# Fourteen record scatters of GpSimd moved over a block boundary, from the node tables to the mixer

## What was changed

The constant `MIX_FROM` goes from 64 to 50. Scatters 50 to 63, fourteen of them, are issued in the mixer's block ahead of scatter 64, and no longer in the block of the node tables. Their number, their order and their data stay as they are.

```diff
-EARLY, NODES_FROM, MIX_FROM = 3, 14, 64
+EARLY, NODES_FROM, MIX_FROM = 3, 14, 50
 STORED_EARLY = 6
```

## What the kernel has to compute

```python
xn = _layernorm(x, axis=-1)                                  # 1250 nodes x 512
# _L0_gnn_ref(xn, edge_sh, edge_attr, edge_index, ...)
pre = irrep_linear(x, W_pre0, b_pre0, W_pre1)                # per node: the "node tables"
g = silu(concat([x0, n1], -1) @ W_g1 + b_g1) @ W_g2 + b_g2
x = irrep_linear(xg, W_nd0, b_nd0, W_nd1)
w = ssp(edge_attr @ W_f1) @ W_f2 * (ssp(s0 @ W_s1) @ W_s2)   # per edge
out = segment_sum(edge_feat, edge_dst, num_segments=1250)
...
# _L0_mix_ref(xn, ...)
dots = einsum('bhid,bhjd->bhij', q, k) * SCALE               # 8 heads of 64
out = einsum('bhij,bhjd->bhid', relu(dots), v)
out = _layernorm(out, ln_gamma, ln_beta) @ w_out + b_out
```

## The kernel as it stood

| | before |
|---|---|
| median of 3 runs | 2968.62 us (2964.15 to 2970.09) |
| profiled execution, its own time | 2976.58 us |
| span of the profile | 2974.8 us |
| busy: TensorE | 2654.2 us (89%) |
| busy: VectorE | 1746.1 us (59%) |
| busy: POOL (GpSimd) | 1540.3 us (52%) |
| busy: ScalarE | 1393.8 us (47%) |
| scatters of records (line 688) | 323, 324.7 us busy, mean 1005 ns |

### Its profile

The page is one execution under the profiler, slowest core; times in us unless marked ns, Lnnn a source line. Parts: engine busy times, 40 slices in busy tenths (PEclk is TensorE's granted clock), DMA queues, the critical chain, the costliest instruction groups (busy, mean ns, idle before and its releaser), DMA issues. The chain is left out here.

```text
span 2974.8 us, 40092 instructions
## 1 busy us (share of the span) xinstructions
PE 2654.2 (89%) x12633; PEld 1400.8 (47%) x12633; DVE 1746.1 (59%) x2675; ACT 1393.8 (47%) x3277; POOL 1540.3 (52%) x1471
## 2 busy tenths in 40 slices
PE   1699998599999999999999979999995899999956
PEld 1543333344444444444444448533332338678633
DVE  7212234599999989999989966134444523044512
ACT  1112221488888888888888841023332201255310
POOL 4777774677777777777777701257772000000033
PEclk9799999799999999999999988999997899999958
DMA  4421011777777777777777734198896200000454
GB/s 127 134 62 34 25 32 52 239 257 251 266 243 269 248 260 264 251 262 254 255 258 255 254 90 153 31 383 319 321 327 189 77 0 1 0 1 1 142 179 147
DMA packets 195560, 514.01 MB, mean 173 GB/s; under 512 B 49905, under 2 KB 72845, under 8 KB 195453
## 3 DMA queue, kind: packets, MB, share of 16 engines
q0 software_dynamic: 116176, 334.46, 34.4%
q1 hardware_dynamic: 79277, 178.15, 17.3%
HBM read 544.06 MB, written 46.97 MB: 199 GB/s over the span
## 5 line engine op out<-in xcount | busy, mean ns | idle before, releaser
L827 POOL DMA_INDIRECT edge_at_d<-table_d,edge_ids x360 | 468.3, 1301 | 166.5 <-issue 92.6
L835 POOL DMA_INDIRECT edge_at_s<-table_s,edge_ids x360 | 369.3, 1026 | 137.7 <-issue 129.7
L1005 ACT ACTIVATE edge_scaled<-edge_at_s,edge_rec 128x256 f32<-128x256 f32 x1080 | 440.1, 493 | 0.0
L918 PE MATMUL edge_sums<-edge_msg,edge_spread 128*125 128x512 f32 x720 | 387.5, 620 | 4.3 <-DVE edge_msg L1128 4.3
L688 POOL DMA_INDIRECT records<-records_rec,records_slot x323 | 324.7, 1005 | 108.3 <-issue 95.0
L2668 POOL MEMSET switch_none<- 16x128 f32 x1 | 0.2, 194 | 569.1 <-POOLq L1588 569.1
L919 PE MATMUL edge_sums<-edge_scaled,edge_spread 128*125 128x384 f32 x720 | 292.4, 488 | 0.0
L1096 DVE TENSOR_TENSOR edge_ww<-edge_wb,edge_wa_sb 128x1024 f32<-128x1024 f32 x180 | 219.6, 1220 | 33.9 <-ACT edge_wa_sb L992 33.7
L888 PE MATMUL edge_wa<-edge_out_w,edge_hidden 32*128 32x512 f32 x720 | 204.5, 641 | 17.6 <-DVE edge_ww L1096 13.3
L919 PEld LDWEIGHTS edge_sums<-edge_scaled,edge_spread 128*125 128x125 f32 x720 | 135.7, 188 | 174.9 <-issue 174.9
L892 PE MATMUL edge_wb<-edge_out_w,edge_hidden 32*128 32x512 f32 x720 | 204.5, 644 | 0.0
(11 more groups left out here) (422 smaller groups left out, 5169.0 us busy)
## 6 DMA issues: line engine op xcount, KB each, us to landing
experts_mat<-in_L_ffn_w_dram SPq DMA_DIRECT2D x54, 1024.0 KB, 8.8
ffn_mat<-in_L_ffn_w_dram SPq DMA_DIRECT2D x42, 1024.0 KB, 8.4
sw_switch<-in_L_ffn_expert_w_dram SPq DMA_DIRECT2D x16, 1024.0 KB, 9.6
edge_rec<-records SPq DMA_DIRECT2D x90, 80.0 KB
records_rec<-in_edges_dram POOLq DMA_DIRECT2D x9, 660.0 KB, 4.3
edge_at_d<-table_d,edge_ids POOLq DMA_INDIRECT x360
edge_at_s<-table_s,edge_ids POOLq DMA_INDIRECT x360
records<-records_rec,records_slot POOLq DMA_INDIRECT x323
```

The lines of the kernel that those rows point to most:

```text
L827: pool.indirect_dma_start(out=at_d[:, rd, j, :], out_offset=None, in_=table_d, in_offset=bass.IndirectOffsetOnAxis(ap=ids[:, rr, j, 0:1], ...
L835: pool.indirect_dma_start(out=at_s[:, rs, j, :], out_offset=None, in_=table_s, in_offset=bass.IndirectOffsetOnAxis(ap=ids[:, rr, j, 1:2], ...
L918: pe.matmul(sums[0:P, :], spread[:, c % 2, j, :], msg[:, c % 2, j, :], start=(j == 0), stop=False)
L1005: done = act.activation(scaled[:, c % 2, j, m, :, :], units[:, 1 + m:5:3 - m, :], ACT.Copy, scale=rec[:, c % RINGR, j, 33 + m:34 + m])
```

## On the chip

Change in run time: -0.39%.

| | before | after |
|---|---|---|
| median of 20 runs | 2973.43 us (2964.15 to 2979.13) | 2960.93 us (2952.14 to 2969.61) |
| ratio | 1 | 0.9961, 95% interval 0.9950 to 0.9972 |
| span of the profile | 2974.8 us | 2950.6 us |

The kernel is faster by 0.39%: 2973.43 x 0.0039 = 11.6 us, by the interval 8.3 to 14.9 us. The two spans differ by 24.2 us, more than the runs do.

The account below looks back on a forecast made before the run. The prediction took POOL's scatters to hold the node tables' block open and TensorE to bound the mixer, whose length stays. It summed 2968.6 - 11.3 = 2957.3 us and predicted 2957 us, range 2951 to 2964 us.

Parts of the forecast that it names:

- POOL ends the node tables' block, and taking scatters out of it moves the mixer's start: End of the node tables: POOL's scatters alone hold the block open; moving fourteen takes 17.8 us from POOL there.
- SyncE ends the block after the change, and the boundary behind it costs the same 4.5 us as behind POOL: 11.3 us: Node tables' end: SyncE's stores end the block at 123.86 us; the mixer starts at about 128.3 us, 11.3 us sooner.
- The mixer is bound by TensorE, and its work keeps its length: Mixer: TensorE is busy 140.00 us of a 140 us stretch, POOL 106.85 us beside it; the length stays.
- POOL takes 17.8 us more in the mixer, of 24.5 us of slack, and stays hidden: Mixer: POOL gets 17.8 us more work within 24.5 us of slack, ending some 6.7 us ahead of VectorE.
- If the landing of the last scatters ends the mixer, the time goes up by 6.5 us: Mixer's end: if landing already ends it, time rises 6.5 us to 2975 us; slower by over 0.2% given 0.05.

## Looking back

### Why the time came out as predicted, and which terms did not

The main cause of the gain: before, POOL's scatters alone held the block of the node tables open, 14.2 us past VectorE's last row (135.13 against 120.90 us), and no engine could begin the mixer until POOL was through. With fourteen of them moved, the mixer starts 2.24 us behind VectorE's last row, where it was 18.73 us. That is 16.5 us sooner; 3.2 us are lost again at the mixer's end, and 13.3 us remain. The runs show 11.6 us (8.3 to 14.9). The predicted 2957 us started from a median of 2968.6 us; from the later median of 2973.43 us the same forecast of 11.3 us gives 2962.1 us, and 2960.93 us was measured.

Point by point:

- *POOL ends the node tables' block, and taking scatters out of it moves the mixer's start.* Right. With seven moved the start came 10.5 us sooner and with eleven 13.1 us; with twenty-four it came 17.0 us sooner, hardly more than with fourteen, since SyncE then ends the block (the mixer started 0.5 us behind its last issue).
- *SyncE ends the block after the change, and the boundary behind it costs the same 4.5 us as behind POOL: 11.3 us.* The engine was right, the cost was mis-sized. The 4.5 us were POOL's own, from its last scatter to the next block. Behind SyncE's last issue it was 0.5 us, with fourteen moved and with twenty-four alike, which is 4.0 us more gained; the prediction had allowed for one to three us there. Another 1.2 us came from SyncE itself, whose last issue ended 1.72 us behind VectorE's last row, where it was 2.96 us before. So this term was worth 16.5 us and not 11.3.
- *The mixer is bound by TensorE, and its work keeps its length.* Right: 369.85 us before and 369.91 us after, from its start to VectorE's last row. TensorE's granted clock was 0.50 (1.2 GHz) for the first 5.6 and 5.8 us of it in both, so the shorter idle stretch ahead of the mixer, 3.04 us and not 19.5, gave nothing back through the clock.
- *POOL takes 17.8 us more in the mixer, of 24.5 us of slack, and stays hidden.* Wrong in both numbers. POOL's scatters in the mixer ended 345.30 us behind its start before and 367.08 us after: 21.8 us more. And the slack isn't counted from the last issue: behind the last packets of the scatters, whose landing POOL waits for, the next block starts 7.8 to 8.0 us later wherever POOL is last. Before, the last packets moved until 486.8 us, so POOL was through at about 494.6 us, and the edge stage started at 513.25 us: an estimate of 18.6 us of slack, by these rows. 21.8 - 18.6 = 3.2 us, which is what the edge stage's start lost. The run with twenty-four scatters moved shows the same at full size: the edge stage started 21.14 us behind VectorE's last row, where it was 3.77 us, and the whole gain was gone (ratio 0.9999).
- *If the landing of the last scatters ends the mixer, the time goes up by 6.5 us.* The mechanism was real, but only past the eleventh scatter moved, and in the change it cost 3.2 us against a gain that was larger than forecast.

So the size came out by luck: two errors of 5.2 us and 3.2 us, of opposite sign, mostly cancelled (-11.3 forecast, -13.3 in the traces). Eleven scatters moved gave the same (ratio 0.9962) with no loss at the mixer's end; the change has gone a few scatters past the point where the mixer's end begins to cost.

Why a scatter costs more in the mixer: some of them meet VectorE. Timeline of the kernel after, rows of the two engines in the mixer:

```profile
391.86 0.68 DVE L1444 TENSOR_TENSOR mixin_x<-mixin_x,mixin_bias 125x512 f32<-125x512 f32 x1
391.95 1.44 POOL L688 DMA_INDIRECT records<-records_rec,records_slot  x1 [0.30 <-issue]
393.61 0.68 DVE L1444 TENSOR_TENSOR mixin_x<-mixin_x,mixin_bias 125x512 f32<-125x512 f32 x1
393.69 1.44 POOL L688 DMA_INDIRECT records<-records_rec,records_slot  x1 [0.30 <-issue]
395.36 0.68 DVE L1444 TENSOR_TENSOR mixin_x<-mixin_x,mixin_bias 125x512 f32<-125x512 f32 x1
395.44 1.44 POOL L688 DMA_INDIRECT records<-records_rec,records_slot  x1 [0.31 <-issue]
```

A scatter that begins 0.09 us behind the start of such an addition of two tensors in SBUF, while it still runs, takes 1.44 us and not 0.97 us, so that its period becomes VectorE's own 1.75 us and the next one meets it too. In the kernel before the same ten additions lengthened four scatters to 1.44 us or more, in the kernel after nine. Four more, of 1.41 to 1.43 us, stand in the last 26 us of POOL's part after, each begun 0.17 to 0.18 us behind the start of VectorE's row that adds the residual, which also has two inputs in SBUF:

```profile
461.59 0.74 DVE L1471 SCALAR_TENSOR_TENSOR mixin_x<-mix_probs,mix_rstd,mixin_x 125x512 f32<-125x512 f32 x1
461.77 1.41 POOL L688 DMA_INDIRECT records<-records_rec,records_slot  x1 [0.30 <-issue]
```

Before, POOL's part ended 4 us into that stretch. Nine more long scatters at about 0.45 us each are 4.0 us: 14 x 1.27 + 4.0 = 21.8 us, the whole of what POOL took more.

The Trainium skill says on its page "SBUF — State Buffer", section "SBUF: two separate sides", that VectorE and GpSimd share a pair of ports under an exclusive lock, and that a VectorE operation with two inputs in SBUF holds it against a GpSimd operation that reads SBUF. The trace agrees, as the scatter's slots lie in SBUF: 1.44 us against 0.97 us for the scatters that begin during such an addition of 0.68 us. That the lock is the cause is argued from this coincidence; no run here took the additions away.

### What to carry to other kernels

Where engines meet at a block's end, list for each engine when it is through, with its tail: work of an engine that nobody in this block needs belongs in a later block where another engine is the limit, up to the slack that is left there. Count that slack from where the engine is really through (for DMAs that are waited for, the landing and the closing behind it), and expect moved work to cost what its new neighbours make of it, here 1.56 us a scatter (21.8 / 14) and not 1.27 us. A small series over the amount moved finds the point where both ends balance.

### What the runs showed of the hardware

- The tail of POOL behind its last scatter at a block's end isn't a constant: in the node tables it was 4.50 us before, 3.93 us with seven moved, 6.13 us with eleven and 5.32 us with fourteen and two tiles' stores. In the last two the scatter's packets moved late, until 3.8 us and 2.7 us behind the issue, among SyncE's stores, and in the first two until 0.9 us behind it; from the last packets on it was 2.3 to 3.6 us (in the fourth case only if POOL ended the block, which isn't shown). What POOL does in that time no run shows.
- Where the block also waits for the landing, at the mixer's end, it was 7.8 to 8.0 us from the last packets to the next block, in three kernels (with fourteen moved, with twenty-four, and with fourteen and the stores), with no DMA or engine at work in most of it, and in all of it with twenty-four moved. How it divides between the landing's report and the closing was not measured. The Trainium skill, on its page "DMA: Bandwidth & Descriptors", section "Anatomy of one DMA — SWDGE (gpsimd) path", puts the fixed cost of a DMA at about 2.0 us, most of it the receipt of the write; the 7.8 us here hold more than that, and no run here splits them.
- TensorE's granted clock at the mixer's start went with up to 2.9 us of the mixer's length: 367.0 us where it stayed at 1.00, 369.9 us where it was 0.50 for the first 5.6 to 5.9 us. Before the mixer TensorE had been idle for 2.66 us in the one run in which it stayed (fourteen moved, and two tiles' stores); with the change alone it was at 0.50 after 3.04 us of idle, and with twenty-four moved, after 2.50 us, it fell to 0.50 as the mixer began.
